# ScalarE copies each convolved tile from PSUM to SBUF, and VectorE's taps read the copy

## Chip, cores and metric

One core of a Trainium2 chip. The metric is the device time of one execution in microseconds, as the median of several runs.

## What is computed

A language-model block on 64 sequences of 128 tokens, width 192: a quantised embedding, a Mamba-2 style mixer, and two mixtures of four experts. The change touches the mixer's projection and its causal convolution of four taps over 640 channels:

```python
zxbcdt = feature @ in_proj_w.T                      # 192 -> 384 + 640 + 6
z = zxbcdt[..., :D_INNER]
xBC = zxbcdt[..., D_INNER:D_INNER + D_XBC]
dt = jax.nn.softplus(zxbcdt[..., -NHEADS:] + dt_bias)
xp = jnp.pad(xBC, ((0, 0), (D_CONV - 1, 0), (0, 0)))
xconv = sum((conv_w[:, k] * xp[:, k:k + L, :] for k in range(D_CONV))) + conv_b
xBC = jax.nn.silu(xconv)
...
y = ssd(x * dt[..., None], dt * A, Bm, Cm) + D[:, None] * x
y = y * jax.nn.silu(z)
y = y * jax.lax.rsqrt(jnp.mean(y * y, axis=-1, keepdims=True) + EPS) * norm_w
out = y @ out_proj_w.T
```

## The kernel before

The mixer runs over 16 groups of four sequences (512 tokens) in a software pipeline: in one turn each engine works on up to five groups at different steps (g1 to g5 in the code). Channels lie on the partitions, tokens along the columns. For a group TensorE projects eight tiles of 128 x 512 into two PSUM banks, `mm0` and `mm1`, in turn: five tiles that are convolved (m = 0 to 4), then three of the gate z. ScalarE starts a convolved tile with the last tap and the bias (`start`), VectorE adds the three other taps in place (`conv`), each of them reading the bank. Projection m needs its bank, so m = 2 to 6 wait for `s_cv`, which VectorE counts up after its last tap of tile m - 2. Each engine runs its own part of the turn in a fixed order, with semaphores between them; after the 16 groups comes the stage of the experts, which has none of this code.

Of the kernel before, what the change touches and what calls it, by code (L numbers as in the profile page):

```python
# [24 lines left out]
P = 128  # L25
# [4 lines left out]
GS = 4  # L30
NG = SEQS // GS
GL = GS * L
# [3 lines left out]
XT, ZT = XBC // P, INNER // P  # L36
# [37 lines left out]
def wait(eng, sem, value):  # L74

    if not (isinstance(value, int) and value <= 0):
        eng.wait_ge(sem, value)
# [57 lines left out]
def build(nc, A, out):  # L135
    with ExitStack() as ctx:
        def sb(name, shape, dt=F32, c=ctx):
            return c.enter_context(nc.sbuf_tensor(name, shape, dt))

        def sem(name):  # L140
            return ctx.enter_context(nc.semaphore(name))
# [40 lines left out]
        a = ctx.enter_context(ExitStack())  # L182
# [16 lines left out]
        rstd1, more1, shift1, minus1, var1 = (sb(n, [P, 2, GS], c=a) for n in ("rstd1", "more1", "shift1", "minus1", "var1"))  # L199
        xt_a, xt_b = sb("xt_a", [P, 2, GL], c=a), sb("xt_b", [P, 2, GL], c=a)  # L200
        xbc = sb("xbc", [P, 2, XT, GL], c=a)
        zs = sb("zs", [P, 2, ZT, GL], c=a)
        dab, dtu = (sb(n, [P, 2, GS, HEADS], c=a) for n in ("dab", "dtu"))
        sd = sb("sd", [P, 2, GS, SIDE], c=a)
# [48 lines left out]
        mm = [mm0, mm1]  # L253
# [8 lines left out]
        s_vr = sem("var1_s")  # L262
        s_ve, s_rstd, s_rs1, s_xn, s_hx = sem("stats1"), sem("rstd1_s"), sem("norm1_s"), sem("xn_s"), sem("hx_s")
        s_tr1, s_xt = sem("transposed1"), sem("xt_s")
        s_mm, s_ci, s_cv, s_xbc, s_z = sem("projected"), sem("conv_started"), sem("conv_done"), sem("xbc_s"), sem("z_s")
        s_zc = sem("z_copied")
        s_nr2 = sem("norm2_s")
# [361 lines left out]
        def _(act):  # L629
# [15 lines left out]
            def body(t, g1, g2, g3, g4, g5):  # L645
# [12 lines left out]
                def start(m):  # L658

                    if g2 is None:  # L660
                        return
                    p = g2 % 2
                    if m == 0:
                        wait(act, s_yd, GS * (g2 - 1))
                    elif m == XT:
                        wait(act, s_y2, GS * (g2 - 1))
                    act.wait_ge(s_mm, (XT + ZT) * g2 + m + 1)
                    if m < XT:
                        nc.scalar.activation(xbc[:, p, m, :], mm[m % 2][:, :], ACT.Identity, bias=cb[:, m:m + 1],  # L669
                                             scale=cw[:, m, TAPS - 1:TAPS]).then_inc(s_ci, 1)  # L670
                    elif m == XT:
                        nc.scalar.copy(zs[:, p, m - XT, :], mm[m % 2][:, :]).then_inc(s_zc, 1)
                    else:
                        nc.scalar.activation(zs[:, p, m - XT, :], mm[m % 2][:, :], ACT.Silu).then_inc(s_zc, 1)
# [105 lines left out]

                decays(0)
                start(0)
                start(1)
                decays(1)
                normed2()
                squares()

                from_tp(g5, 2, 0)
                start(2)
                start(3)  # L790
                from_tp(g5, 2, 1)
# [68 lines left out]
        def _(pe):  # L860
# [5 lines left out]
            def body(t, g1, g2, g3, g4, g5):  # L866
# [78 lines left out]
                def project(m):  # L945

                    if g2 is None:
                        return
                    p = g2 % 2
                    if m < 2:  # L950
                        pe.wait_ge(s_xt, 2 * g2 + 1 + m)
                    if m < 2:
                        wait(pe, s_zc, ZT * (g2 - 1) + m + 2)
                    elif m - 2 < XT:
                        pe.wait_ge(s_cv, XT * g2 + m - 1)
                    else:
                        pe.wait_ge(s_zc, ZT * g2 + m - 1 - XT)
                    column = lambda m_: INNER + m_ * P if m_ < XT else (m_ - XT) * P
                    mmul(mm[m % 2][:, :], win_a[:, column(m):column(m) + P], xt_a[:, p, :], start=True, stop=False)  # L959
                    if m % 2 == 1:  # L960
                        for n in range(2):
                            r, c0 = slice(n * DB, (n + 1) * DB), column(m - 1 + n)
                            mmul(mm[n][:, :], win_b[r, c0:c0 + P], xt_b[r, p, :], start=False, stop=True).then_inc(s_mm, 1)  # L963
# [40 lines left out]
                def prefixes():  # L1004
# [9 lines left out]
                    for j in range(n - 1):  # L1014
# [3 lines left out]
                         start=False, stop=True).then_inc(s_pf, 1)  # L1018

                project(0)  # L1020
                cbx(0)
                seg(0)
                project(1)
                seg(1)
                y(0)
                cbx(1)

                project(2)
                to_tp(g5, 2, 0)
                project(3)  # L1030
# [120 lines left out]
        def _(dve):  # L1151
# [4 lines left out]
            def link(ins):  # L1156
                n_setup[0] += 1
                ins.then_inc(c_setup, 1)
                dve.wait_ge(c_setup, n_setup[0])
# [49 lines left out]
            def body(t, g1, g2, g3, g4, g5):  # L1209
# [58 lines left out]
                def conv(m):  # L1268
                    if g2 is None:
                        return  # L1270
                    p, link = g2 % 2, chains["tap"]
                    dve.wait_ge(s_ci, XT * g2 + m + 1)
                    src = mm[m % 2][:, :].rearrange("p (j t) -> p j t", j=GS)
                    dst_ = xbc[:, p, m, :].rearrange("p (j t) -> p j t", j=GS)
                    for back in range(1, TAPS):
                        ins = stt(out=dst_[:, :, back:L], in0=src[:, :, 0:L - back],  # L1276
                                  scalar=cw[:, m, TAPS - 1 - back:TAPS - back], in1=dst_[:, :, back:L],
                                  op0=ALU.mult, op1=ALU.add)
                        if back < TAPS - 1:
                            link(ins)  # L1280
                    ins.then_inc(s_cv, 1)
# [104 lines left out]

                weights(0)
                conv(0)
                conv(1)
                y(0)  # L1390

                weights(1)
                conv(2)
                conv(3)
                y(1)
# [303 lines left out]
```

## Time and profile before

| | before |
|---|---|
| median of 3 runs | 1159.0 us (1158.45 to 1166.02) |
| profiled execution, its span | 1165.82 us, 1164.1 us |
| TensorE busy | 961.3 us (83%) |
| VectorE busy | 686.0 us (59%) |
| ScalarE busy | 579.1 us (50%) |
| GpSimd busy | 528.1 us (45%) |
| the taps (L1276), 240 | 175.2 us busy, 42.4 us of idle time before them, 36.7 of it ended by ScalarE's start (L669) |
| the starts (L669), 80 | 58.7 us busy, 116.7 us of idle time before them, 112.0 of it ended by TensorE (L963) |
| projection, first matmul (L959), 256 | 154.6 us busy, 46.3 us of idle time before them, 31.5 of it ended by the taps |

The busy shares are means over the whole span; the taps start between 34.2 and 589.5 us, and what is busy in the mixer has to be read from windows of that stage. Idle time "ended by" a line is the time in which the engine stood before an instruction until that line released it.

### The profile page before, as it was taken

To read this page: it belongs to the slowest core of one execution; us is meant where nothing else is said; L and a number is where in the kernel's file an instruction comes from. 1 tells how busy PE (TensorE), PEld (TensorE's weight loads), DVE (VectorE), ACT (ScalarE), POOL (GpSimd) and SP (SyncE) were. 2 spreads that over 40 slices of the span, in tenths; PEclk is the share of its full clock that TensorE was granted. 3 is DMA by queue.
4 is the path that set the end of the run, shared out by engine and by line. 5 is a ranking of instruction groups with operands and counts; after the bars stand their busy time and mean duration, and the time that the engine had idled before them with its cause. 6 is when DMAs were issued, how large, how long until landed. Compare 5 with 4: busy or idle time off the path is not lost.

```text
span 1164.1 us, 20248 instructions
## 1 busy us (share of the span) xinstructions
PE 961.3 (83%) x5735; PEld 622.2 (53%) x5736; DVE 686.0 (59%) x2019; ACT 579.1 (50%) x1193; POOL 528.1 (45%) x628
## 2 busy tenths in 40 slices
PE   0677889888899889988986549999879887889985
PEld 0234455545555455554555327677657665767764
DVE  2678998999989898998883346667111102122121
ACT  3457886769777596876862113223223222223230
POOL 6222445453463444624233322433666666654443
PEclk9889998999999898998988569999899988999997
DMA  4900011101111011100010022341111121122210
GB/s 108 314 16 11 15 41 43 41 4 42 42 43 42 3 42 42 43 28 3 29 56 29 30 60 85 104 139 51 44 51 50 44 57 47 44 64 65 70 46 24
DMA packets 49996, 61.48 MB, mean 53 GB/s; under 512 B 22524, under 2 KB 41688, under 8 KB 49412
## 3 DMA queue, kind: packets, MB, share of 16 engines
q0 software_dynamic: 16704, 30.54, 9.1%
q1 hardware_dynamic: 28580, 24.93, 7.1%
q10 hardware_dynamic: 4640, 5.13, 1.5%
q8 instruction: 36, 0.59, 0.2%
q14 instruction: 36, 0.29, 0.1%
HBM read 36.24 MB, written 25.92 MB: 53 GB/s over the span
## 4 chain that ended last, share of the span: by engine, by line
PE 40%; DVE 22%; ACT 13%; issue 10%; another core or an unknown queue 8%; POOL 2%; DMA 1%; DVEq 1%; SPq 1%; ACTq 0%; POOLq 0%
DVE xbc L1276 9%; PE mm L959 5%; PE mm L1083 5%; PE mm L1079 5%; PE cx L1095 4%; PE yb L1095 4%; PE mm L963 4%; PE sg L1079 3%; DVE mix L1296 2%; PE sg L879 2%; ACT rows_s L694 2%; ACT xbc L669 2%; ACT h L641 2%; PE tp L929 1%
## 5 line engine op out<-in xcount | busy, mean ns | idle before, releaser
L1276 DVE SCALAR_TENSOR_TENSOR xbc<-mm,cw,xbc 128x508 f32<-128x508 f32 (+2 forms) x240 | 175.2, 741 | 42.4 <-ACT xbc L669 36.7
L959 PE MATMUL mm<-xt_a,win_a 128*128 128x512 f32 x256 | 154.6, 688 | 46.3 <-DVE xbc L1276 31.5
L832 ACT ACTIVATE ht<-mm,b1s 128x256 f32<-128x256 f32 x102 | 44.9, 474 | 263.0 <-PE sg L1083 178.9
L1584 DVE TENSOR_TENSOR osb<-cx,res 128x192 f32<-128x192 f32 x40 | 14.3, 357 | 194.3 <-remote 99.3
L566 POOL DMA_INDIRECT out_dram<-osb,ids_s x80 | 84.1, 1051 | 95.5 <-DVE osb L1584 78.0
L547 POOL DMA_INDIRECT xg<-hr_dram,ids x80 | 77.9, 974 | 107.7 <-DVE res L1574 63.3
L669 ACT ACTIVATE xbc<-mm,cb,cw 128x512 f32<-128x512 f32 x80 | 58.7, 774 | 116.7 <-PE mm L963 112.0
L489 POOL TENSOR_TENSOR ybuf<-ybuf,zs 128x384 f32<-128x384 f32 x64 | 70.1, 1096 | 96.8 <-DVE ybuf L1309 96.2
L1079 PE MATMUL mm<-fx_a,w1a_t 128*128 128x256 f32 x240 | 85.3, 439 | 25.5 <-issue 13.6
L1083 PE MATMUL mm<-fx_b,w1b_t 64*128 64x256 f32 x240 | 87.1, 444 | 0.0
L1083 PE MATMUL sg<-fx_b,w1b_t 64*128 64x256 f32 x240 | 87.1, 444 | 0.0
L1095 PE MATMUL cx<-w2s,ht 128*128 x408 | 83.4, 356 | 1.7 <-issue 1.6
L959 PEld LDWEIGHTS mm<-xt_a,win_a 128*128 128x128 f32 x256 | 41.8, 205 | 78.2 <-DVE xbc L1276 43.3
L512 POOL DMA_INDIRECT list_c<-tok,desti x64 | 63.9, 999 | 38.8 <-DVE desti L1385 21.8
L1095 PE MATMUL yb<-w2s,ht 128*128 x408 | 77.1, 339 | 4.0 <-issue 3.9
L963 PE MATMUL mm<-xt_b,win_b 64*128 64x512 f32 x256 | 77.5, 684 | 0.0
L532 POOL DMA_INDIRECT list_u<-tok,slot x64 | 62.9, 983 | 30.2 <-issue 18.0
L1095 PEld LDWEIGHTS cx<-w2s,ht 128*128 128x128 f32 x408 | 73.5, 209 | 4.6 <-issue 4.5
L1079 PE MATMUL sg<-fx_a,w1a_t 128*128 128x256 f32 x240 | 75.2, 397 | 0.6 <-issue 0.6
L1296 DVE SCALAR_TENSOR_TENSOR mix<-dec,cbm 128x768 f32<-128x768 f32 x64 | 72.1, 1126 | 6.1 <-ACT dec L654 6.0
L974 PE MATMUL misc<-wo,ybuf 128*128 128x192 f32 x384 | 73.3, 343 | 1.8 <-DVE hr L1324 0.9
L1095 PEld LDWEIGHTS yb<-w2s,ht 128*128 128x128 f32 x408 | 71.4, 200 | 5.7 <-issue 5.7
(230 smaller groups left out, 2047.4 us busy)
## 6 DMA issues: line engine op xcount, KB each, us to landing
hr_dram<-hr SPq DMA_DIRECT2D x16, 768.0 KB
w2s<-in_w2c_dram SPq DMA_DIRECT2D x4, 576.0 KB
w2s_u<-in_w2u_dram ACTq DMA_DIRECT2D x4, 576.0 KB
list_c<-fill SPq DMA_DIRECT2D x2, 1032.0 KB
list_u<-fill SPq DMA_DIRECT2D x2, 1032.0 KB
w1a<-in_w1c_dram SPq DMA_DIRECT2D x4, 384.0 KB
w1a_u<-in_w1u_dram ACTq DMA_DIRECT2D x4, 384.0 KB
xg<-hr_dram,ids POOLq DMA_INDIRECT x80
```

Source lines behind the costliest of these rows:

```text
L489: nc.gpsimd.tensor_tensor(ybuf[:, p, :, js], ybuf[:, p, :, js], zs[:, p, :, js], ALU.mult).then_inc(s_y2, 1)
L547: nc.gpsimd.indirect_dma_start(out=xg[:, v, t, :], out_offset=None, in_=hr_dram[:, :], in_offset=bass.IndirectOffsetOnAxis(ap=ids[:, v, t, ...
L566: nc.gpsimd.indirect_dma_start(out=out_rows, out_offset=bass.IndirectOffsetOnAxis(ap=ids_s[:, v, t, 0:1], axis=0), in_=osb[:, v, t, :], in ...
L669: nc.scalar.activation(xbc[:, p, m, :], mm[m % 2][:, :], ACT.Identity, bias=cb[:, m:m + 1], scale=cw[:, m, TAPS - 1:TAPS]).then_inc(s_ci, 1)
L959: mmul(mm[m % 2][:, :], win_a[:, column(m):column(m) + P], xt_a[:, p, :], start=True, stop=False)
L963: mmul(mm[n][:, :], win_b[r, c0:c0 + P], xt_b[r, p, :], start=False, stop=True).then_inc(s_mm, 1)
L974: last = mmul(misc[:, OUTC + j * D:OUTC + (j + 1) * D], ybuf[:, g4 % 2, c, (2 * q + j) * L:(2 * q + j + 1) * L], wo[:, c, :], start=(c == ...
L1079: mmul(o[n], w1a_t[:, v, (3 * n + c) * P:(3 * n + c + 1) * P], fx_a[:, :], start=True, stop=False)
L1083: last = mmul(o[n], w1b_t[r, v, c * P:(c + 1) * P], fx_b[r, :], start=False, stop=True)
L1095: last = mmul(outp[t][:, 0:D], ht[:, v, k, t * P:(t + 1) * P], w2_[:, ds(e * (FC * D) + k * D, D)], start=(k == 0), stop=(k == FC - 1))
L1276: ins = stt(out=dst_[:, :, back:L], in0=src[:, :, 0:L - back], scalar=cw[:, m, TAPS - 1 - back:TAPS - back], in1=dst_[:, :, back:L], op0=A ...
L1296: stt(out=mix[:, j % 2, :, :], in0=dec[:, j % 2, :, :], scalar=1.0, in1=cbm[:, :].unsqueeze(1).broadcast_to([P, HEADS, P]), op0=ALU.min, o ...
```

## The change

ScalarE, after it has started a convolved tile, copies the projected tile from its bank to `raw`, a new SBUF buffer of five tiles (one for each m, used anew in every group). VectorE's taps read `raw` instead of the bank and wait for the copy too. The projection that needs the bank waits for the copy (`s_raw`) instead of for the last tap. ScalarE's copy waits until the taps of the same tile in the group before are done.

```diff
+        raw = sb("raw", [P, XT, GL], c=a)
...
+        s_raw = sem("tile_copied")
...
                     if m < XT:
                         nc.scalar.activation(xbc[:, p, m, :], mm[m % 2][:, :], ACT.Identity, bias=cb[:, m:m + 1],
                                              scale=cw[:, m, TAPS - 1:TAPS]).then_inc(s_ci, 1)
+                        wait(act, s_cv, XT * (g2 - 1) + m + 1)
+                        nc.scalar.copy(raw[:, m, :], mm[m % 2][:, :]).then_inc(s_raw, 1)
...
                     elif m - 2 < XT:
-                        pe.wait_ge(s_cv, XT * g2 + m - 1)
+                        pe.wait_ge(s_raw, XT * g2 + m - 1)
...
                     dve.wait_ge(s_ci, XT * g2 + m + 1)
-                    src = mm[m % 2][:, :].rearrange("p (j t) -> p j t", j=GS)
+                    dve.wait_ge(s_raw, XT * g2 + m + 1)
+                    src = raw[:, m, :].rearrange("p (j t) -> p j t", j=GS)
```

## Rows read from the trace of the kernel before

**Rows 1.** Waits between 200 and 530 us (total us, times, longest); the big silu there.

```profile
ACT xbc L669 <- PE mm L963: 52.1, 25, 3.2
...
DVE xbc L1276 <- ACT xbc L669: 15.9, 17, 3.0
...
L682 ACT ACTIVATE xbc<-xbc x9: 2337/2340/2341, 229.5 to 520.2; 128x2560 f32<-128x2560 f32 x9
```

**Rows 2.** Timeline of one turn: start, us, engine, line, in brackets the idle time.

```profile
325.57 1.45 ACT L669 ACTIVATE xbc<-mm,cb,cw 128x512 f32<-128x512 f32 x2 [2.93 <-issue]
...
326.38 4.50 DVE L1276 SCALAR_TENSOR_TENSOR xbc<-mm,cw,xbc 128x508 f32<-128x508 f32 x6 [2.71 <-ACT xbc L669]
```

**Rows 3.** Busy time in a window; ns (min/median/max) of taps and mix; a copy by ScalarE.

```profile
100.00:500.00 400.00, 356.75 (x2445) 202.88 (x2447) 364.47 (x1029) 304.95 (x565) 188.68 (x226) 0.96 0.10 32
...
L1276 DVE SCALAR_TENSOR_TENSOR xbc<-mm,cw,xbc x240: 733/740/748, 34.2 to 589.5; 128x508 f32<-128x508 f32 x40, 128x500 f32<-128x500 f32 x40, 128x504 f32<-128x504 f32 x40
L1296 DVE SCALAR_TENSOR_TENSOR mix<-dec,cbm x64: 948/1072/1653, 67.2 to 622.1; 128x768 f32<-128x768 f32 x64
...
L746 ACT COPY x2t_a<-tp 128x512 f32<-128x512 f32 x9 | 5.2, 582 | 8.2 <-issue 4.2 <-remote 4.0
```

## Prediction

> In the convolution stage, some 555 of the kernel's 1164 us, VectorE comes nearest to setting the pace. A group of four sequences takes 36.3 us (eight intervals of the big silu) [rows 1], and between 100 and 500 us VectorE is busy for 364 of 400, TensorE for 357, ScalarE for 305 [rows 3]. What VectorE still loses, it loses mostly in front of the taps: 15.9 us in 330, that is 1.7 us a group, up to 3.0 at a time, while ScalarE itself waits for the projection [rows 1]. The loop is: taps of tiles 0 and 1 free the banks, TensorE projects tiles 2 and 3, ScalarE starts them, VectorE had stood for 2.71 us [rows 2].
>
> The change cuts the loop. Tiles 2 and 3 can be projected while VectorE is still in the taps of 0 and 1; the wait of 2.7 us should shrink to a few tenths, since ScalarE comes to tile 2 only after its other work. Gain: about 1.5 us a group.
>
> It adds five copies to ScalarE, 0.58 us each [rows 3], 2.9 us a group. ScalarE waits for 52.1 us in 330 before these very activations, 5.7 us a group [rows 1], so most of it falls into idle time. But tile 0 comes to VectorE one copy later (0.6 us a group lost), and tile 4's copy stands in ScalarE's dense second half: 0.3 lost.
>
> The taps read SBUF instead of PSUM. A tap takes 0.740 us now; the mix, whose two inputs are in SBUF, takes 0.948 at best for 768 columns, which by some 1.04 ns a column gives 0.68 for a tap: 0.06 x 15 = 0.9 us a group. The mix's median of 1.072, beside GpSimd, says that part is given back [rows 3]; I count 0.6.
>
> Sum: 1.5 - 0.6 - 0.3 + 0.6 = 1.2 us a group, times 16 = 19 us: 1140 us. The expert stage stays.
>
> The strongest way to the other side: ScalarE, in order and late by its copies, holds up decays and silus, and taps next to GpSimd stretch as the mix does, to 0.84; 1.5 us a group more, 1183 us.
>
> I expect 1140 us, 8 times in 10 between 1122 and 1157; faster by over 1% 0.71, within 1% 0.18, slower 0.11.

## Result, and the profile after

The kernel became slower, by a little over 1%.

| | before | after |
|---|---|---|
| median | 1159.0 us (3 runs); 1167.5 us (10 runs, these three and seven beside the kernel after) | 1179.7 us (10 runs, 1173.5 to 1182.7) |
| ratio of after to before, 95% interval | | 1.0118 (1.0081 to 1.0155) |
| profiled execution, its span | 1165.8 us, 1164.1 us | 1173.8 us, 1172.1 us |
| last start of ScalarE's squares (end of the mixer) | 629.0 us | 640.1 us |
| ScalarE busy | 579.1 us | 618.4 us |
| VectorE busy | 686.0 us | 690.1 us |
| GpSimd busy | 528.1 us | 549.1 us |

The kernel before also ran beside the experiments, at medians of 1160.0 us (chip of the first four) and 1158.3 us (chip of the last two). Each ratio below is to the kernel before on the same chip, and medians are compared only between kernels that ran on one chip. Ratios are taken from fast runs alone, so that one run of 4901.6 us of the kernel before and one of 1195.6 us of the third experiment count in the medians and not in the ratios.

The mixer's last squares start 11.1 us later in the profiled executions: the loss arises in the mixer. Three lines of the profile of the kernel after, the taps, the projection and the starts:

```profile
L1281 DVE SCALAR_TENSOR_TENSOR xbc<-raw,cw,xbc 128x508 f32<-128x508 f32 (+2 forms) x240 | 179.6, 759 | 41.6 <-ACT raw L674 28.0
...
L963 PE MATMUL mm<-xt_a,win_a 128*128 128x512 f32 x256 | 149.0, 667 | 10.8 <-ACT zs L678 8.0
...
L671 ACT ACTIVATE xbc<-mm,cb,cw 128x512 f32<-128x512 f32 x80 | 62.7, 783 | 94.2 <-PE mm L967 91.7
```

TensorE no longer waits for the taps: its idle time before the projection fell from 46.3 to 10.8 us. But VectorE's idle time before the taps is what it was, 41.6 us against 42.4, with the copy (`raw`, L674) as its new end, and the taps are busy for 4.4 us more. The longest waits of VectorE in the stage of the mixer after (total us, times, longest):

```profile
DVE xbc L1281 <- ACT raw L674: 23.1, 26, 2.3
DVE xbc L1281 <- ACT xbc L671: 7.8, 3, 3.6
DVE mix L1301 <- ACT dec L656: 5.6, 4, 2.4
DVE sd L1232 <- PE misc L947: 4.8, 3, 3.3
```

The same view of TensorE's waits after:

```profile
PE tp L1005 <- ACT hr L730: 16.4, 10, 1.8
PE sg L883 <- ACT rows_s L698: 11.2, 10, 1.2
PE tp L933 <- ACT x2t_b L750: 10.2, 13, 0.8
```

TensorE's old wait for the taps (24.7 us in the same stage before) is replaced by waits for ScalarE in other places, above all for `hr`, the normalised rows of another group.

So where is the lost time? From the first tap of group 1 to the first tap of group 15 the kernel before takes 501.5 us and the kernel after 514.4. In this stretch VectorE is busy 5.4 us longer (the taps alone 4.3) and idle 7.5 us longer: its waits before the taps grew from 28.5 to 30.4 us, and a new wait of 4.5 us stands before `sd`, a small copy whose input TensorE transposes after ScalarE has written it (`side_s`, for which TensorE now waits too, 6.8 us in the stage). This is one profiled run of each kernel.

**Where VectorE waits.** I went through VectorE's timeline turn by turn and added up the idle time before the taps of each tile (groups 1 to 15; tiles 1 and 3 follow without a wait). Group 7 stands beside it.

| idle before the taps of | before, sum | after, sum | before, group 7 | after, group 7 |
|---|---|---|---|---|
| tile 0 | 13.5 us | 18.4 us | 0.81 us | 1.36 us |
| tile 2 | 14.5 us | 6.5 us | 0.33 us | 0.30 us |
| tile 4 | 0.9 us | 6.0 us | 0 | 0 |

Odd and even groups differ. At tile 2 every odd group waited 0.33 us before; the even ones from group 2 to 14 waited 0.33, 2.73, 0.84, 2.71, 2.32, 0.68 and 2.26 us, and after the change 0.30, 0, 0.63, 0.62, 0.63, 0.63 and 1.10. So the early release did shorten the long waits. At tile 0 the odd groups waited 0.19 to 2.47 us before (0.64 in the median) and 0 to 1.36 after (1.33 in the median).

Group 7 in both kernels shows what the release does in an odd group. The timeline before (start, us, engine, line; in brackets the idle time ahead):

```profile
279.38 1.44 ACT L669 ACTIVATE xbc<-mm,cb,cw 128x512 f32<-128x512 f32 x2 [0.99 <-PE mm L963]
280.19 4.51 DVE L1276 SCALAR_TENSOR_TENSOR xbc<-mm,cw,xbc 128x508 f32<-128x508 f32 x6 [0.81 <-ACT xbc L669]
281.46 1.86 ACT L726 ACTIVATE hr<-hr,shift,rstd 128x192 f32<-128x192 f32 x4
282.54 1.12 PE L959 MATMUL mm<-xt_a,win_a 128*128 128x512 f32 x2 [0.86 <-DVE xbc L1276]
283.50 0.60 PE L1001 MATMUL tp<-ident,hr 128*128 128x128 f32 x4
284.75 1.12 PE L959 MATMUL mm<-xt_a,win_a 128*128 128x512 f32 x2 [0.65 <-DVE xbc L1276]
285.81 1.13 PE L963 MATMUL mm<-xt_b,win_b 64*128 64x512 f32 x4
287.78 2.95 DVE L1276 SCALAR_TENSOR_TENSOR xbc<-mm,cw,xbc 128x508 f32<-128x508 f32 x4 [0.33 <-ACT xbc L669]
```

The timeline after, the same turn:

```profile
279.29 0.78 ACT L671 ACTIVATE xbc<-mm,cb,cw 128x512 f32<-128x512 f32 x1 [0.99 <-PE mm L967]
279.97 0.58 ACT L674 COPY raw<-mm 128x512 f32<-128x512 f32 x1
280.65 4.51 DVE L1281 SCALAR_TENSOR_TENSOR xbc<-raw,cw,xbc 128x508 f32<-128x508 f32 x6 [1.36 <-ACT raw L674]
281.32 0.30 PEld L963 LDWEIGHTS mm<-xt_a,win_a 128*128 128x128 f32 x2
282.33 1.88 ACT L730 ACTIVATE hr<-hr,shift,rstd 128x192 f32<-128x192 f32 x4
284.26 0.66 PE L1005 MATMUL tp<-ident,hr 128*128 128x128 f32 x4 [1.81 <-ACT hr L730]
284.75 1.02 PE L963 MATMUL mm<-xt_a,win_a 128*128 128x512 f32 x2
285.71 1.13 PE L967 MATMUL mm<-xt_b,win_b 64*128 64x512 f32 x4
288.23 2.31 DVE L1281 SCALAR_TENSOR_TENSOR xbc<-raw,cw,xbc 128x508 f32<-128x508 f32 x3 [0.30 <-ACT raw L674]
```

After the change TensorE loads the weights for tile 2 at 281.32, 1.2 us earlier than before. Then it comes to the transposes of `hr`, which its program puts between tiles 2 and 3, and stands for 1.81 us: ScalarE comes to `hr` 0.87 us later (282.33 against 281.46), behind two copies. Tile 3 starts at 284.75 in both kernels, and the second halves of the two tiles, which complete the pair (L963 before, L967 after), start at 285.81 and 285.71. So the early release brings the pair to ScalarE only 0.1 us earlier. From the taps of tile 0 to those of tile 2 VectorE needs 7.59 us before and 7.58 after, while the taps of tile 0 themselves start with 1.36 us of waiting instead of 0.81.

### The profile page after: what moved, and what is told of

It is laid out like the page before. It is cut to its first block, busy times and chain, and to the rows that moved or that the text cites. A ratio compares the mean times of both kernels' runs of the same rounds, so it can differ in the third digit from the quotient of the medians.

```text
span 1172.1 us, 20408 instructions
## 1 busy us (share of the span) xinstructions
PE 962.7 (82%) x5735; PEld 622.0 (53%) x5736; DVE 690.1 (59%) x2019; ACT 618.4 (53%) x1273; POOL 549.1 (47%) x628
## 4 chain that ended last, share of the span: by engine, by line
PE 39%; ACT 17%; DVE 14%; issue 13%; another core or an unknown queue 7%; POOL 6%; DMA 1%; DVEq 1%; SPq 1%; ACTq 0%; POOLq 0%
PE cx L1099 5%; PE mm L1087 5%; PE mm L1083 4%; PE mm L963 4%; PE yb L1099 4%; PE mm L967 4%; POOL list_c L514 3%; PE sg L1083 3%; ACT raw L674 2%; PE tp L933 2%; ACT hx L719 2%; DVE xbc L1281 2%; ACT rows_s L698 2%; PE sg L883 2%
## 5 line engine op out<-in xcount | busy, mean ns | idle before, releaser
L1281 DVE SCALAR_TENSOR_TENSOR xbc<-raw,cw,xbc 128x508 f32<-128x508 f32 (+2 forms) x240 | 179.6, 759 | 41.6 <-ACT raw L674 28.0
L963 PE MATMUL mm<-xt_a,win_a 128*128 128x512 f32 x256 | 149.0, 667 | 10.8 <-ACT zs L678 8.0
L671 ACT ACTIVATE xbc<-mm,cb,cw 128x512 f32<-128x512 f32 x80 | 62.7, 783 | 94.2 <-PE mm L967 91.7
L514 POOL DMA_INDIRECT list_c<-tok,desti x64 | 71.3, 1114 | 39.3 <-DVE desti L1390 22.4
L967 PE MATMUL mm<-xt_b,win_b 64*128 64x512 f32 x256 | 79.7, 702 | 0.0
L465 POOL DMA_INDIRECT gath<-in_table_dram,gidx x64 | 67.5, 1055 | 19.6 <-issue 14.6
L883 PE MATMUL sg<-rows_s,rows_t 32*128 32x384 f32 x256 | 64.6, 583 | 12.2 <-ACT rows_s L698 11.2
```

The source lines that it names most:

```text
L514: nc.gpsimd.indirect_dma_start(out=list_c[:, :], out_offset=bass.IndirectOffsetOnAxis(ap=desti[:, p, j:j + 1], axis=0), in_=tok[:, GS * fi ...
L883: last = mmul(bank_[:, 0:HPB * P], rows_t[r:r + ROWS, :], rows_s[r:r + ROWS, j // 2, :, :], start=True, stop=True)
```

## Experiments

Theory 1: the copies act through ScalarE's fixed order and through the taps' wait for them. Theory 2: the taps' reads from SBUF, beside GpSimd, cost the time. The first three runs go from the kernel before to the kernel after in steps, and what the third still lacks is the early release. All edits are shown against the kernel after; in comments on waits, "odd groups" means their median.

**ScalarE's copies alone (copy_unread).**

```diff
-                        nc.scalar.copy(raw[:, m, :], mm[m % 2][:, :]).then_inc(s_raw, 1)
+                        nc.scalar.copy(raw[:, m, :], win_a[:, 0:GL]).then_inc(s_raw, 1)
...
-                        pe.wait_ge(s_raw, XT * g2 + m - 1)
+                        pe.wait_ge(s_cv, XT * g2 + m - 1)
...
-                    dve.wait_ge(s_raw, XT * g2 + m + 1)
-                    src = raw[:, m, :].rearrange("p (j t) -> p j t", j=GS)
+                    src = mm[m % 2][:, :].rearrange("p (j t) -> p j t", j=GS)
```

> ScalarE does a copy of 128x512 after each start, as after the change, but from a weight tile in SBUF, and nobody reads it: the taps read the bank without a wait for the copy, and the bank is free after the taps, as before the change. So this adds ScalarE's five copies a group (some 2.9 us) and nothing else. Theory 1 (ScalarE's fixed order: what stands behind the copies comes later and holds up TensorE and VectorE): ratio to the kernel before 1.008 to 1.015. Theory 2 (the taps' reads from SBUF, beside GpSimd, cost the time, and the copies fall into ScalarE's idle time): 0.998 to 1.004.

Measured: median 1163.8 us, ratio 1.0045 (1.0012 to 1.0077), between what the two theories gave. The waits at tiles 0 and 2 in odd groups are 0.81 and 0.38 us. Some 49 us of added work on ScalarE costs about 5 us.

**The taps wait for the copy, but still read the bank (copy_awaited).**

```diff
-                        pe.wait_ge(s_raw, XT * g2 + m - 1)
+                        pe.wait_ge(s_raw, XT * g2 + m - 1)
+                        pe.wait_ge(s_cv, XT * g2 + m - 1)
...
-                    src = raw[:, m, :].rearrange("p (j t) -> p j t", j=GS)
+                    src = mm[m % 2][:, :].rearrange("p (j t) -> p j t", j=GS)
```

> The copy comes from the bank, the taps wait for it but still read the bank, and the bank is free only after the taps and the copy. Against the run with the copy that nobody waits for, this adds the later start of the taps, about 0.6 us for a tile where VectorE had been waiting: 30 waits of the kernel before, up to 18 us. Theory 1: ratio 1.015 to 1.03. Theory 2: 1.004 to 1.012, since the taps still read PSUM and take 0.740 us.

Measured: 1.0187 (1.0137 to 1.0237), inside theory 1's range and above theory 2's. This is the large step: 1163.8 to 1181.8 us. It isn't the clock: runs with a mean granted clock of 0.912 to 0.914 took 1165.8 to 1173.3 us with the copies alone and 1180.2 to 1185.6 us here. The timeline of this run in group 7:

```profile
296.19 4.51 DVE L1282 SCALAR_TENSOR_TENSOR xbc<-mm,cw,xbc 128x508 f32<-128x508 f32 x6 [1.35 <-ACT raw L674]
...
304.38 2.30 DVE L1282 SCALAR_TENSOR_TENSOR xbc<-mm,cw,xbc 128x508 f32<-128x508 f32 x3 [0.94 <-ACT raw L674]
```

VectorE's waits for the start in the stage, in the run with the copies alone:

```profile
DVE xbc L1280 <- ACT xbc L671: 20.4, 28, 2.1
```

And in this run, for the copy:

```profile
DVE xbc L1282 <- ACT raw L674: 43.9, 32, 3.6
```

The wait grows by 0.54 us at tile 0 and by 0.56 at tile 2; 1.10 us a group, times 16 as if all groups were like the odd ones, is 17.6 us, and the medians differ by 18.0. The sum of the waits for ScalarE before the taps grows by more, from 20.4 us to 46.2 (43.9 for the copy, 2.3 for the start), in one profiled run of each. One thing besides the wait differs between the two runs: the copy reads the bank here and a weight tile there (0.58 and 0.61 us).

**The taps read the copy, the bank stays held (copy_read_late).** Only the added `pe.wait_ge(s_cv, ...)` of the run above remains; the operand is `raw`.

> The whole change but for the early release: the taps read the copy, the next projection still waits for the taps (and the copy). Against the run before it in this list only the operand of the taps moves from PSUM to SBUF. Theory 1: no more than 0.3% above that run. Theory 2: 0.8 to 1.5% above it, with taps longer than 0.8 us and GpSimd's operations longer too. The early release is worth what the kernel after is faster than this one: by the waits of TensorE for the taps (24.7 us in the stage) I expect 0.5 to 1.5% under either theory.

Measured: 1.0198 (1.0142 to 1.0253) against 1.0187. The step from PSUM to SBUF is 0.1%, not told from zero; the two intervals leave about 0.7% open either way. Theory 2 falls as the main cause, since the large step came with the taps still reading the bank. Contention with GpSimd came with this step all the same: the longest tap went from 747 to 1519 ns, and ScalarE's wait for GpSimd's part of the first norm (`xn`) from 0.3 to 10.5 us. It didn't reach the total. The release, the one thing that this run lacks of the whole change, is worth about 0.8% (1.0198 to 1.0118, taken on different chips); the last squares start at 651.9 us here and at 640.1 after.

**The whole change with a short copy (short_copy).**

```diff
-                        nc.scalar.copy(raw[:, m, :], mm[m % 2][:, :]).then_inc(s_raw, 1)
+                        n = GL if g2 == 0 else 32
+                        nc.scalar.copy(raw[:, m, 0:n], mm[m % 2][:, 0:n]).then_inc(s_raw, 1)
```

> The whole change, but from the second group on the copy takes 32 columns of 512 (the taps then read what the first group left there, so the values of the convolution are not the reference's, and the routing of the experts moves a little with them). The copy shrinks from 0.58 us to about 0.2; all else of the change stays, the taps' reads of SBUF too. The stage is to be read from the first to the last big silu: 536.6 us before, 548.4 after. Theory 1: 520 to 535 us. Theory 2: 542 to 548 us.

Measured: 537.4 us from the first to the last big silu, median 1157.7 us, ratio 0.9992 (0.9963 to 1.0021). This kernel leaves out 480 of the 512 columns of each copy. With copies of 0.18 us the loss is gone, so the length of the copy makes the loss. But 537.4 us is above theory 1's range, too: even nearly free copies, with the early release, gain nothing over the kernel before. VectorE's waits for the taps fell to 22.0 us from 30.7; the taps took 748 to 781 ns on average by form, against 739 to 743 before, and TensorE's waits for `mix` and ScalarE's for `dec` grew by 8 us each. Waits were moved, not only removed.

**Which copy costs: tile 0 or tile 3 left out.** With the theories narrowed to A (the copy lies between projection and first taps, where VectorE waits) and B (ScalarE's time, wherever it is spent).

```diff
+                        if m != 0:
                             wait(act, s_cv, XT * (g2 - 1) + m + 1)
                             nc.scalar.copy(raw[:, m, :], mm[m % 2][:, :]).then_inc(s_raw, 1)
...
+                        if m - 2 == 0:
+                            pe.wait_ge(s_cv, XT * g2 + m - 1)
+                        else:
+                            pe.wait_ge(s_raw, (XT - 1) * g2 + m - 1 - (m - 2 > 0))
...
+                    src = (mm[m % 2][:, :] if m == 0 else raw[:, m, :]).rearrange("p (j t) -> p j t", j=GS)
```

> As after the change, but tile 0 of every group isn't copied: its taps read the bank, start without a wait for a copy, and the projection of tile 2 waits for these taps as before the change. In the trace after the change VectorE stands before the taps of tile 0 for 18.4 us in groups 1 to 15 (13.5 before), 1.35 us in a typical odd group (0.81 before), and before those of tile 2 for 6.5 (14.5 before). Theory A (the copy lies between the projection and the first taps wherever VectorE waits for ScalarE, above all at tile 0): ratio to the kernel before 1.002 to 1.007, the typical wait at tile 0 back at 0.81 us, that at tile 2 still near 0.3. Theory B (what costs is the copies' share of ScalarE's time, at whatever tile, or the early release lost with it): 1.009 to 1.014, as with the copy of tile 3 left out.

The control is the same edit with 3 in place of 0:

> The control: as after the change, but it is tile 3 that isn't copied, whose taps follow those of tile 2 without a wait; the projection of tile 5 waits for them as before the change. ScalarE is spared as much time as with tile 0 left out, at a place where VectorE doesn't wait for it. Theory A: 1.009 to 1.013, the typical wait at tile 0 still 1.35 us. Theory B: the same as with tile 0 left out, within 0.2%.

Measured: 1.0097 (1.0061 to 1.0132), median 1169.6 us, with tile 0 left out; 1.0157 (1.0118 to 1.0195), median 1177.4 us, with tile 3 left out. The taps of tile 0 in group 7 in the timeline with tile 0 left out:

```profile
283.23 2.30 DVE L1286 SCALAR_TENSOR_TENSOR xbc<-mm,cw,xbc 128x508 f32<-128x508 f32 x3 [0.81 <-ACT xbc L671]
```

And with tile 3 left out:

```profile
289.99 4.51 DVE L1286 SCALAR_TENSOR_TENSOR xbc<-raw,cw,xbc 128x508 f32<-128x508 f32 x6 [1.35 <-ACT raw L675]
```

The waits are as theory A has them, 0.81 and 1.35 us, and one and the same saving for ScalarE differs by 7.9 us with the place; 0.54 us times 16 is 8.6. The two kernels differ in one thing more, the bank that is held until the taps are done. It speaks for the same side: TensorE waits 7.7 us for the taps with tile 0 left out, 0.3 us with tile 3 left out, and yet the first kernel is the faster one. Theory B asked for the same within 0.2% and falls. Both ratios lie above theory A's ranges, though their intervals reach into them: tile 0 is a part of the loss, not all of it. With its copy gone the sum of waits is 6.1 us at tile 0, 11.3 at tile 2 and 5.7 at tile 4. The control isn't told from the whole change (1.0118 on another chip, its interval up to 1.0155).

## Why the prediction was wrong

The prediction said 1140 us, 1.2 us a group faster; the kernel took 1179.7 us, 1.2% above the kernel before. **The main cause: each copy of 0.58 us stands between the projection and the taps that read it, and it comes where VectorE is already waiting for ScalarE in most groups.** With the copies done but not awaited the kernel took 1163.8 us, with the taps waiting for them 1181.8 us: 18 us. With all of the change in place but copies of 32 columns (0.18 us) the loss is gone: 1157.7 us, 0.9992 of the kernel before. The earlier release of the bank gives back about 0.8% (1.0198 of the kernel before with the bank held until the taps are done, 1.0118 with the whole change) and can't pay for the copies. The steps, one by one:

1. *The gain: 1.5 us a group, because VectorE's wait of 2.7 us before the taps of tile 2 shrinks to a few tenths.* The step that failed most. VectorE waited 1.7 us a group before all its taps, and the forecast took nearly all of it back at tile 2, on the strength of one turn with 2.71 us. In the trace before, the wait at tile 2 is 0.33 us in nine of fifteen groups; four waits of 2.3 to 2.7 us make 10.0 of the 14.5 us in all, 0.97 us a group. Nearly as much, 13.5 us, stood at tile 0, whose projection waits for no tap of its own group. After the change tile 2 has 6.5 us left: the gain there was 0.5 us a group, a third of the forecast. The turn that was read lies behind a stretch in which TensorE's clock was low, the second row here (columns: window, length, busy time and count of PE, PEld, DVE, ACT, POOL, granted clock, DMA share, GB/s):

```profile
310.00:318.00 8.00, 6.38 (x35) 2.89 (x35) 7.76 (x25) 5.57 (x11) 4.55 (x5) 1.00 0.01 2
318.00:326.00 8.00, 7.41 (x21) 3.06 (x19) 5.53 (x11) 2.84 (x5) 6.34 (x7) 0.57 0.04 8
```

   A granted clock of 0.57 is a stretch mostly at 1.2 instead of 2.4 GHz; a pair of the projection's matmuls took 2.08 us there and 1.12 us at full clock. The kernel after has such a stretch as well, a little earlier in the turn, and there VectorE stood before tile 0. First the window, then VectorE's timeline, both after:

```profile
310.00:320.00 10.00, 10.00 (x25) 4.55 (x27) 7.19 (x29) 3.50 (x8) 5.72 (x6) 0.51 0.01 2
```

```profile
321.24 4.52 DVE L1281 SCALAR_TENSOR_TENSOR xbc<-raw,cw,xbc 128x508 f32<-128x508 f32 x6 [3.55 <-ACT xbc L671]
```

   In slices of 2 us, the granted clock was under 0.8 for 58 us between 60 and 590 us before, and for 58 us after: the change does not remove these stretches. But the clock isn't the whole of the long waits. Two of the four, the ones that end at 400 and 547 us, come 9 to 10 us after such a stretch, at full clock. In all four turns ScalarE had also stood for 2.2 to 3.0 us before its copy `x2t_a`, which it makes from TensorE's transposes of `hr` (the normalised rows of another group) just before it starts tile 2; before that copy it waited 13.7 us in the stage before and 0.6 us after. That the waits merely moved from tile 2 to tile 0 is not shown either: in groups 8, 10 and 12 tile 0 had 3.55, 2.21 and 2.08 us after the change, and 0, 1.64 and 3.01 before.

2. *Tiles 2 and 3 can be projected while VectorE is in the taps of 0 and 1.* Right for tile 2, 1.2 us earlier in the turn that I compared (group 7). Wrong there for the pair, and ScalarE can start only when the pair is done. TensorE's own order has the transposes of `hr` between the two; `hr` is made by ScalarE behind the copies, and it came 0.87 us later: the pair was done 0.1 us earlier. The prediction looked at the semaphore that was relaxed and not at what stands next in TensorE's queue. A version with another order there wasn't tried.

3. *The copies fall into ScalarE's idle time, but tile 0 loses a copy, 0.6 us a group, and tile 4's costs 0.3.* About right for these two: in odd groups the wait at tile 0 was 0.81 us with the copies not awaited and 1.35 with the taps waiting for them, and at tile 4 the sum went from 0.9 to 6.0 us, 0.3 a group. With the copy of tile 0 left out the kernel took 1169.6 us, with that of tile 3 left out 1177.4 us. Missing was tile 2, where a wait of 0.3 us was already there for the copy to lengthen: in odd groups it went from 0.38 to 0.94 us when the taps waited for the copy and the bank was held until they were done, and the early release brought it back to 0.30. So there the release paid for the copy and gained nothing beyond it. Missing was also that ScalarE's lateness reaches VectorE through TensorE, in the new wait before `sd` (4.8 us in the stage, none before). The copies alone, awaited by nobody, cost 0.45%, about 5 us.

4. *The taps get faster in SBUF, 0.6 us a group.* They didn't: 733 ns at least and 740 in the median before, and after:

```profile
L1281 DVE SCALAR_TENSOR_TENSOR xbc<-raw,cw,xbc x240: 732/744/1521, 35.4 to 598.6; 128x508 f32<-128x508 f32 x40, 128x500 f32<-128x500 f32 x40, 128x504 f32<-128x504 f32 x40
```

   The estimate of 0.68 us was scaled from another operation with other shapes. The Trainium skill, "Perfetto Trace Analysis", section "Optimizing Scalar/DVE Operations", gives VectorE about 60 ns of access overhead on SBUF and 125 on PSUM. By these figures, as an estimate, a tap would have gained up to 65 ns. The traces show 1 ns at the minimum and a median 4 ns longer, and the measurement decides. What the taps did get is contention with GpSimd, which shows in both directions. GpSimd's small operations of the first norm beside the taps (those of 253.29 to 257.80), before:

```profile
254.91 0.23 POOL L472 TENSOR_SCALAR var<-mv 128x4 f32<-128x4 f32 x1
255.23 1.04 POOL L474 TENSOR_TENSOR rstd<-var,neghalf 128x4 f32<-128x4 f32 x1
```

   and after, beside taps from 403.86 to 408.38:

```profile
404.76 0.72 POOL L474 TENSOR_SCALAR var<-mv 128x4 f32<-128x4 f32 x1
405.56 1.51 POOL L476 TENSOR_TENSOR rstd<-var,neghalf 128x4 f32<-128x4 f32 x1
```

   ScalarE waited 10.1 us in the stage for this chain, 0.2 before; and with nothing changed but the taps' operand, from the bank to the copy, this wait went from 0.3 to 10.5 us. The Trainium skill, "SBUF — State Buffer", section "Who interferes with whom", has the rule: a VectorE instruction with two SBUF inputs contends with a GpSimd instruction that reads SBUF, and one with at most one SBUF input, outside the two-port modes, does not. This case's traces agree: the taps with one input in PSUM lie between 733 and 748 ns before, and of the 240 with both in SBUF eight take 803 to 1521 ns after, each of them beside an operation of GpSimd. The taps' sum grew by 4.4 us, where a gain of 9.6 us was forecast. With only the operand moved, the time rose by 0.1%, within the noise. So the gain wasn't there; whether the term is a loss for the whole kernel is open, and it isn't the main cause.

As ratios: copies on ScalarE +0.45%, the taps' wait for them +1.4%, SBUF instead of PSUM +0.1%, the early release -0.8%; together +1.2%. These are differences between neighbouring kernels, so they add up by themselves, and the last two are known to about 0.7% either way. Per group, in the two profiled runs: tile 2 gained 0.5 us (forecast 1.5), the taps lost 0.3 (forecast a gain of 0.6), tile 0 and tile 4 lost 0.3 each (forecast 0.6 and 0.3), and `sd` lost 0.3 (not in the sum). The forecast's gain at tile 2 and its gain in the taps are what turned the sign.

The prediction's strongest way to a loss had the mechanism in part: ScalarE late by its copies, taps stretched next to GpSimd. It put the blame on decays and silus, where the traces show tile 0, tile 2, `hr` and `sd`. Its 1183 us lie 3 us from the measured median, but that is partly luck: it meant 24 us above the kernel before, and the ratio of 1.0118 is 14 us.

## What to carry to other kernels

A copy that frees a buffer early is added to the latency of everything that reads the copy. Compare it with what its consumer waits for in a typical turn, from all turns, never from the one with the longest wait; and look in the queue of the engine that is freed for what stands next, since an engine with a fixed order gains only up to its next wait. If the engine that makes the copy also makes what the freed engine needs next, the gain can cancel itself.

## What the runs showed of the hardware

- VectorE's scalar_tensor_tensor on 128 x 500 to 508 fp32 takes the same with its first input in PSUM (733 ns at least, 740 median) as in SBUF (732, 744), but only the second form is stretched beside GpSimd, to 1521 ns at most in the kernel after.
- ScalarE's copies of 128 x 512 fp32 from PSUM take 0.58 us, of 128 x 32 0.18 us, and 0.61 us for 128 x 512 from SBUF.
- TensorE is busy 88% of the time between 50 and 590 us before the change, and still its granted clock was low there in stretches of some 4 to 12 us. Those from 174 us on began at 174, 246, 318, 384, 454 and 530 us; in the kernel after they came less evenly, at 234, 258, 310, 354, 388, 462 and 544 us. The first wait before taps behind each of the six was 2.73, 0.84, 2.71, 1.64, 3.01 and 1.74 us long.
